# Sparsemax attention: a prefetch hint for VectorE's backward branch, at the head of each pass of its loop

## The chip, the cores and the metric

The kernel runs on one core of a Trainium2 chip. The time is device microseconds of that core for one execution of the whole program; lower is better. Three timed runs of the kernel before stand beside one profiled execution.

## The reference

Six blocks work on x, 32 batches of 100 rows of 256 numbers: a tanh attention, a masked cross-attention, a quantised linear layer, an attention with normed heads, a sparsemax cross-attention and a mixture of 32 experts. A layer norm of (x + block) follows the blocks. The change is in the fifth, which attends from x to a context of 361 rows with 16 heads of 16 numbers:

```
x = _layernorm(x + _L1_xattn_ref(x, ctx_1024, ctx_1024, ...))

def sparsemax(x):
    x = x - jnp.max(x, axis=-1, keepdims=True)
    zs = -jnp.sort(-x, axis=-1)
    cssv = jnp.cumsum(zs, axis=-1) - 1.0
    support = zs > cssv / rho                  # rho = 1, 2, ..., 361
    k = jnp.maximum(jnp.sum(support, axis=-1, keepdims=True), 1)
    tau = jnp.take_along_axis(cssv, k - 1, axis=-1) / k
    return jnp.clip(x - tau, 0.0)

scores = jnp.einsum('bhqd,bhkd->bhqk', qh, kh) * scale
attn = sparsemax(scores)
out = jnp.einsum('bhqk,bhkd->bhqd', attn, vh)      # then @ Wo + bo
```

## The kernel before

The six blocks are stages that run one after the other, with a barrier of all engines between them. `packed_sparse_attention` is the fifth. It takes the 32 batches in order. The 1600 rows of scores of a batch (16 heads by 100 queries) lie packed in 13 tiles of 128 rows by 361 columns, worked on as two groups of 7 and 6 tiles.

For each batch TensorE makes the projections and the scores, and ScalarE copies the scores out of PSUM (`copy_scores`, L2882). VectorE finds candidates for the largest entries of each row: `largest` (L3036) takes the 8 largest of each of 8 parts of a row. `bound` and `refine` (L3052 to L3089) make from them a lower bound for tau, with GpSimd's comparison (`compare`, L2631) in between; the negated bound is the tile `nt0`, written by L3089. ScalarE cuts the scores with it (`cut`, L2890). Then two Newton steps follow: VectorE counts (`number`, L3098), ScalarE sums (`excess`, L2898), and `update` (L3119 to L3130) makes the new value; the last one is `nu2` (L3128). GpSimd subtracts it (`probability`, L2641), TensorE transposes and multiplies with the values, ScalarE copies (`copy_turned`, L2916), and VectorE, GpSimd and the DMA queue finish with the residual, the norm and the store.

Each engine has its own program, an order written out by hand in a function `sequence(m, u)` for batch 2m + u, with semaphores between the engines. `passes` runs a `sequence`: batches 0 and 1 are written out in front, batches 2 to 29 are 14 passes (m = 1 to 14) of a loop whose body holds two batches, and the last two, with the rest of the work that lags behind, are written out again. `passes` is called by GpSimd, TensorE, ScalarE and VectorE; SyncE has a loop of its own.

`sequence` overlaps batches: for VectorE, the first thing in a body is the last `update` of the batch before (its first instruction is L3119) and the last thing is `refine` of the batch that follows (its last instruction is L3089). So from pass to pass VectorE goes from L3089 over the loop's closing compare and branch to L3119. Behind the stage the kernel reads a flag and jumps over a fallback version of the same block that isn't needed; the mixture of experts follows.

Of the kernel before, what the change touches and what calls it, by code (L numbers as in the profile page):

```python
# [26 lines left out]
B = 32  # L27
# [2340 lines left out]
def packed_sparse_attention(nc, x, cT, heads4, Wq, bq, Wk, bk, Wv, bv, WoS, bo, out, sum_max):  # L2368
# [20 lines left out]
    with ExitStack() as ctx:  # L2389
# [202 lines left out]
                sp.wait_ge(*stored[u].at(B // 2, 0))  # L2592
            sp.wait_ge(top_out, 16)

        def passes(eng, body):

            body(0, 0, behind=False)
            body(0, 1)
            with eng.Fori(1, B // 2 - 1) as m:
                body(m, 0)  # L2600
                body(m, 1)
            body(B // 2 - 1, 0, later=False)
            body(B // 2 - 1, 1, ahead=False, later=False)
            body(B // 2, 0, here=False, ahead=False, later=False)

        @block.gpsimd
        def _(pool):
# [75 lines left out]
            compare(0, 0, 0, 0)  # L2683
            compare(0, 0, 0, 1)
            passes(pool, sequence)

        @block.tensor
        def _(pe):
# [158 lines left out]
            for i in range(10):  # L2847
                scores(0, 0, i)
            passes(pe, sequence)

        @block.scalar
        def _(act):
# [56 lines left out]
            def copy_turned(m, u, q, t):  # L2909
                n = 2 * m + u  # L2910
                f = NK * q + t
                kn = KEYS[t][1]
                _, c0, cn = quad(q)
                act.wait_ge(*ov_done.at(n, 0))
                act.wait_ge(*tr_done.at(n, f + 1))
                act.activation(pT[0:kn, t, c0:c0 + cn], tr[f % 2][0:kn, 0:cn], ACT.Relu).then_inc(ca_done.sem, 1)  # L2916
# [85 lines left out]
            for i in range(7):  # L3002
                copy_scores(0, 0, i)
            passes(act, sequence)

        @block.vector
        def _(dve):
# [258 lines left out]
                refine(0, 0, 0, 0, first, j)  # L3266
            for j in range(7):
                refine(0, 0, 0, 1, first, j)
            passes(dve, sequence)
            dve.wait_ge(*worst_done.at(B, 0))  # L3270
            dve.tensor_reduce(top[:, :], worst[:, :], AX.X, ALU.max).then_inc(top_step, 1)

# [839 lines left out]
```

## Time and profile before

| | before |
|---|---|
| median of 3 runs | 4163.66 us (4158.6 to 4169.7) |
| span of the profiled execution | 4163.3 us |
| busy: TensorE / VectorE / ScalarE / GpSimd | 77% / 54% / 53% / 35% |
| the stage of the change | about 2116 to 3470 us of the span |

The busy shares are over all six stages. The page cuts the span in 40 slices of 104 us each, with a digit for the busy tenths of each engine; slices 21 to 33 are the sparsemax stage. A number on a waiting engine is idle time in front of an instruction, and the name behind the arrow is what ended it. "issue" stands for time in which the profile shows nothing that the engine waited for. Register, branch and wait instructions are carried out by an engine's sequencer and aren't counted as busy.

### The profile page before, as it was taken

Reading aid. Unit: us, or ns where it says so; the run is one execution under the profiler, and the core shown is the slowest. Engines: PE = TensorE matmul, PEld = TensorE weight load, DVE = VectorE, ACT = ScalarE, POOL = GpSimd, SP = SyncE. Lnnn points to the kernel's source line nnn. Section 1 sums busy time; section 2 is a strip of 40 time slices with the busy share of each in tenths; the row PEclk is TensorE's granted clock in tenths of the full one; section 3 lists DMA queues with packets and bytes.
Section 4 is the critical chain, followed back from the end, with each engine's and each line's share of the span. In section 5 each row is a group of like instructions: output and inputs, shape, how many; then the busy total and the mean of one; then the engine's idle time right before and its main releaser. Section 6 shows DMA issues by size and latency. Waiting matters only on the chain. (4 is left out here: it accounts for less than half of the span.)

```text
span 4163.3 us, 83513 instructions
## 1 busy us (share of the span) xinstructions
PE 3203.5 (77%) x21166; PEld 1978.6 (48%) x21166; DVE 2250.9 (54%) x10359; ACT 2196.6 (53%) x6653; POOL 1452.4 (35%) x2228
## 2 busy tenths in 40 slices
PE   7999998888888823888857777777777785687772
PEld 5666665566666622444424444444444444344441
DVE  1222222466666675666648888878887882211112
ACT  3433333466666601777738777777777782221110
POOL 1111111355555535555524444444443441110005
PEclk9999999899999966888858888887888775999996
DMA  1000000111111011000010000000000003206773
GB/s 61 20 12 12 14 14 10 56 37 38 36 37 35 26 38 48 21 22 22 21 39 15 18 17 17 20 16 18 16 18 16 18 8 128 77 31 207 225 228 110
DMA packets 111885, 189.45 MB, mean 46 GB/s; under 512 B 11150, under 2 KB 95886, under 8 KB 105550
## 3 DMA queue, kind: packets, MB, share of 16 engines
q1 hardware_dynamic: 102094, 166.32, 12.9%
q10 hardware_dynamic: 7200, 14.68, 0.9%
q0 software_dynamic: 2400, 6.56, 0.5%
q14 instruction: 151, 1.24, 0.1%
q8 instruction: 40, 0.66, 0.1%
HBM read 149.90 MB, written 37.62 MB: 45 GB/s over the span
## 5 line engine op out<-in xcount | busy, mean ns | idle before, releaser
L3036 DVE MAX8 sa_cand<-sa_s 128x8 f32<-128x45 f32 (+3 forms) x3328 | 405.6, 191 | 37.1 <-ACT sa_s L2882 30.9
L2765 PE MATMUL sa_tr<-sa_ident,sa_s 128*128 128x128 f32 (+3 forms) x1248 | 276.5, 339 | 187.5 <-POOL sa_s L2641 100.2
L852 ACT ACTIVATE ca_p<-ca_sm,ca_nb 100x361 f32<-100x361 f32 x512 | 301.9, 591 | 210.9 <-DVE ca_nb L936 209.9
L672 POOL TENSOR_SCALAR ca_p<-ca_p,ca_rec 100x361 f32<-100x361 f32 x512 | 286.8, 579 | 344.2 <-DVE ca_rec L950 343.9
L2641 POOL TENSOR_SCALAR sa_s<-sa_s,sa_unit,sa_nu 128x361 f32<-128x361 f32 (+1 forms) x416 | 261.4, 644 | 317.5 <-DVE sa_nu L3128 317.5
L2765 PEld LDWEIGHTS sa_tr<-sa_ident,sa_s 128*128 128x128 f32 (+3 forms) x1248 | 185.9, 179 | 284.9 <-issue 274.4
L2890 ACT ACTIVATE sa_s<-sa_s,sa_nt 128x361 f32<-128x361 f32 (+1 forms) x416 | 244.3, 592 | 94.1 <-DVE sa_nt L3089 94.1
L936 DVE CUSTOM_DVE_ANT_0 ca_sm<-ca_sc,ca_mb 100x361 f32<-100x361 f32 x512 | 252.3, 526 | 69.3 <-PE ca_sc L759 56.4
L2898 ACT ACTIVATE sa_spare_a<-sa_s,sa_nu 128x361 bf16<-128x361 f32 (+1 forms) x416 | 246.8, 594 | 69.5 <-DVE sa_nu L3130 69.3
L2631 POOL TENSOR_TENSOR sa_over<-sa_cand,sa_tc 128x280 f32<-128x280 f32 (+3 forms) x128 | 99.3, 776 | 453.2 <-DVE sa_tc L3055 277.6
L2751 PE MATMUL sa_sc<-sa_kT,sa_qm 32*128 32x361 f32 (+3 forms) x768 | 227.9, 522 | 20.5 <-ACT sa_s L2882 20.0
L2916 ACT ACTIVATE sa_pT<-sa_tr 128x512 f32<-128x512 f32 (+5 forms) x384 | 181.7, 497 | 103.6 <-PE sa_tr L2765 100.7
L770 PEld LDWEIGHTS ca_tr<-ca_ident,ca_p 100*128 100x128 f32 (+1 forms) x1536 | 171.9, 154 | 102.3 <-issue 73.5
L770 PE MATMUL ca_tr<-ca_ident,ca_p 100*128 100x100 f32 (+1 forms) x1536 | 208.8, 260 | 3.2 <-POOL ca_p L672 2.5
L3098 DVE TENSOR_SCALAR_CACHE_REDUCE sa_spare_d<-sa_s 128x361 bf16<-128x361 f32 (+1 forms) x416 | 202.9, 518 | 0.3 <-ACT sa_s L2890 0.3
L1628 ACT ACTIVATE na_p<-na_sm,na_nb 100x100 f32<-100x100 f32 x512 | 186.6, 370 | 22.3 <-DVE na_nb L1693 20.6
L2730 PE MATMUL sa_yo<-sa_wv,sa_cTs 128*128 128x256 f32 (+1 forms) x384 | 155.2, 544 | 50.8 <-DVE sa_vm L3025 50.7
L465 DVE TENSOR_TENSOR ta_vpre<-ta_proj,ta_bvs 100x512 f32<-100x512 f32 x64 | 44.3, 692 | 276.2 <-PE ta_proj L337 276.2
L2882 ACT ACTIVATE sa_s<-sa_sc 128x361 f32<-128x361 f32 (+1 forms) x416 | 178.1, 463 | 18.7 <-PE sa_sc L2751 14.2
L285 POOL TENSOR_SCALAR_AFFINE_SELECT ta_pT<-ta_pT 100x400 f32<-100x400 f32 x128 | 67.9, 542 | 318.6 <-ACT ta_pT L428 314.3
L1457 POOL TENSOR_TENSOR na_rs<-na_rs,na_half 100x32 f32<-100x32 f32 x32 | 174.5, 5453 | 2.7
L2751 PEld LDWEIGHTS sa_sc<-sa_kT,sa_qm 32*128 32x128 f32 (+3 forms) x768 | 83.1, 183 | 155.5 <-ACT sa_s L2882 92.6
(323 smaller groups left out, 7683.4 us busy)
## 6 DMA issues: line engine op xcount, KB each, us to landing
ea_we<-m_experts SPq DMA_DIRECT2D x40, 1024.0 KB, 6.4
ea_wd<-m_experts SPq DMA_DIRECT2D x40, 512.0 KB
ca_cTs<-cT SPq DMA_DIRECT2D x32, 361.0 KB
sa_cTs<-cT SPq DMA_DIRECT2D x32, 361.0 KB
rows_in<-me_zeros ACTq DMA_DIRECT2D x1, 7168.0 KB
ea_xe<-rows_in SPq DMA_DIRECT2D x40, 128.0 KB
rows_out<-ea_ye ACTq DMA_DIRECT2D x40, 128.0 KB
ca_ms<-mask SPq DMA_DIRECT2D x32, 141.0 KB
```

The lines of the kernel that those rows point to most:

```text
L672: ins = pool.tensor_scalar(p[:, r, j, :], p[:, r, j, :], rec[:, r, j:j + 1], 1.0, ALU.mult, ALU.mult)
L770: mm = pe.transpose(tr[f % 2][0:kn, j * S:(j + 1) * S], p[:, r, j, k0:k0 + kn], ident[0:S, 0:S])
L852: act.activation(p[:, r, j, :], sm[:, r % 2, j, :], ACT.Exp, bias=nb[:, r % 2, j:j + 1], scale=-1.0, accum_out=den[:, r, j:j + 1]).then_in ...
L936: dve.tensor_tensor_reduce(sm[:, r % 2, j, :], sc[j][0:S, 0:S2], mb[:, u, :], -1 / 4, 3e38, ALU.add, ALU.min, nb[:, r % 2, j:j + 1]).then_ ...
L1628: act.activation(p[:, r, j, :], sm[:, r, j, :], ACT.Exp, bias=nb[:, r, j:j + 1], scale=-1.0, accum_out=den[:, r, j:j + 1]).then_inc(exp_do ...
L2641: pool.tensor_scalar(s[0:rows, u, i, :], s[0:rows, u, i, :], unit[0:rows, :], nu2[0:rows, i:i + 1], ALU.mult, ALU.add).then_inc(p_done.sem, 1)
L2751: mm = pe.matmul(bank[0:rows, 0:S2], qm[hr, u, P * i:P * i + rows], kT[hr, u, i // 7, :], start=True, stop=True)
L2765: mm = pe.transpose(tr[f % 2][0:kn, c0:c0 + rows], s[0:rows, u, i, k0:k0 + kn], ident[0:rows, 0:rows])
L2890: act.activation(s[0:rows, u, i, :], s[0:rows, u, i, :], ACT.Relu, bias=nt0[0:rows, i:i + 1], accum_out=total[0:rows, i:i + 1]).then_inc(r ...
L2898: ins = act.activation(spare_a[0:rows, i, :], s[0:rows, u, i, :], ACT.Relu, bias=nu1[0:rows, i:i + 1], accum_out=total[0:rows, i:i + 1])
L3036: ins = dve.max(cand[0:rows, i, q, :], s[0:rows, u, i, PART[q]:PART[q + 1]])
L3098: ins = dve.tensor_scalar(spare_d[0:rows, i, :], s[0:rows, u, i, :], u1[0:rows, i:i + 1] if step else 0.0, 0.0, ALU.is_gt, ALU.add, accum_ ...
```

## The change

`passes` gets an argument `hint`. Its loop is opened by the general `nc.Fori` with the one engine named, instead of the engine's own `Fori`, so that `hint_back_edge` can be given. [...] VectorE's call sets it; the other three callers don't. Nothing else differs.

```diff
-        def passes(eng, body):
+        def passes(eng, body, hint=False):
 
             body(0, 0, behind=False)
             body(0, 1)
-            with eng.Fori(1, B // 2 - 1) as m:
+            with nc.Fori(1, B // 2 - 1, engines=bass.OrderedEngineSet([eng.engine]), hint_back_edge=hint) as m:
                 body(m, 0)
                 body(m, 1)
             body(B // 2 - 1, 0, later=False)
...
-            passes(dve, sequence)
+            passes(dve, sequence, hint=True)
```

## Rows read from the trace of the kernel before

**Rows 1.** The page: busy time of each engine, and two engines' slices.

```profile
PE 3203.5 (77%) x21166; PEld 1978.6 (48%) x21166; DVE 2250.9 (54%) x10359; ACT 2196.6 (53%) x6653; POOL 1452.4 (35%) x2228
...
DVE  1222222466666675666648888878887882211112
ACT  3433333466666601777738777777777782221110
```

**Rows 2.** VectorE's waits, 2100 to 3450 us: total, times, longest.

```profile
DVE sa_count L3119 <- issue: 51.9, 14, 4.2
DVE sa_over L3065 <- POOL sa_over L2631: 51.4, 98, 1.1
DVE sa_cand L3036 <- ACT sa_s L2882: 30.9, 1, 30.9
...
DVE sa_spare_d L3098 <- ACT sa_s L2890: 0.3, 1, 0.3
```

**Rows 3.** VectorE's timeline at backward branches: start, length, [idle before <-releaser].

```profile
2312.21 0.17 DVE L3089 TENSOR_TENSOR sa_nt<-sa_low 128x7 f32<-128x7 f32 x1 [0.36 <-DVE sa_low L3086]
2316.27 0.17 DVE L3119 TENSOR_SCALAR sa_count<-sa_signs 128x4 f32<-128x4 f32 x1 [3.89 <-issue]
...
3057.55 0.17 DVE L3119 TENSOR_SCALAR sa_count<-sa_signs 128x4 f32<-128x4 f32 x1 [4.20 <-issue]
...
3222.22 0.17 DVE L3119 TENSOR_SCALAR sa_count<-sa_signs 128x4 f32<-128x4 f32 x1 [3.85 <-issue]
...
3304.55 0.17 DVE L3119 TENSOR_SCALAR sa_count<-sa_signs 128x4 f32<-128x4 f32 x1 [3.97 <-issue]
```

**Rows 4.** The same timeline at the loop's entry and at its exit.

```profile
2233.99 0.17 DVE L3119 TENSOR_SCALAR sa_count<-sa_signs 128x4 f32<-128x4 f32 x1 [0.20 <-issue]
...
3382.74 0.17 DVE L3089 TENSOR_TENSOR sa_nt<-sa_low 128x7 f32<-128x7 f32 x1 [0.36 <-DVE sa_low L3086]
3383.02 0.17 DVE L3119 TENSOR_SCALAR sa_count<-sa_signs 128x4 f32<-128x4 f32 x1
```

**Rows 5.** VectorE's timeline behind taken branches of two earlier stages' loops.

```profile
886.31 0.54 DVE L936 CUSTOM_DVE_ANT_0 ca_sm<-ca_sc,ca_mb 100x361 f32<-100x361 f32 x1 [0.30 <-issue]
...
1734.73 0.26 DVE L1693 CUSTOM_DVE_ANT_0 na_sm<-na_sc,na_cm 100x100 f32<-100x100 f32 x1 [0.36 <-PE na_sc L1525]
```

**Rows 6.** Busy time by stretch: window, us, engines' busy (xinstructions), clock, DMA.

```profile
2233.99:2312.49 78.50, 63.14 (x405) 36.85 (x404) 67.90 (x390) 64.25 (x199) 33.74 (x50) 0.83 0.07 19
2316.27:2394.67 78.40, 61.89 (x397) 36.29 (x397) 67.91 (x390) 59.82 (x186) 33.73 (x50) 0.78 0.06 16
2316.27:2398.54 82.27, 65.27 (x406) 37.65 (x406) 67.91 (x391) 63.69 (x199) 33.73 (x50) 0.79 0.06 17
3304.55:3382.91 78.36, 62.82 (x402) 36.20 (x402) 67.88 (x390) 60.09 (x187) 33.74 (x50) 0.80 0.05 15
```

**Rows 7.** Instruction queue: 2312.4 to 2316.2, 2316.3 to 2394.6, 2116 to 3383 us.

```profile
q14 instruction: 2, 0.02, 1.4%
...
q14 instruction: 5, 0.04, 0.2%
...
q14 instruction: 106, 0.87, 0.2%
```

**Rows 8.** ScalarE's timeline in three places, and ScalarE's and GpSimd's waits in the stage.

```profile
2309.92 0.59 ACT L2898 ACTIVATE sa_spare_a<-sa_s,sa_nu 64x361 bf16<-64x361 f32 x1
...
2310.50 1.17 ACT L2882 ACTIVATE sa_s<-sa_sc 128x361 f32<-128x361 f32 x3
...
2321.30 0.60 ACT L2916 ACTIVATE sa_pT<-sa_tr 128x512 f32<-128x512 f32 x1 [3.66 <-PE sa_tr L2765]
...
ACT sa_s L2890 <- DVE sa_nt L3089: 94.1, 59, 12.2
...
POOL sa_s L2641 <- DVE sa_nu L3128: 313.1, 63, 7.3
```

**Rows 9.** The end of the stage: ScalarE's and VectorE's last waits for each other.

```profile
3440.53 0.60 ACT L2890 ACTIVATE sa_s<-sa_s,sa_nt 128x361 f32<-128x361 f32 x1 [2.92 <-DVE sa_nt L3089]
...
3453.97 0.17 DVE L3119 TENSOR_SCALAR sa_count<-sa_signs 128x4 f32<-128x4 f32 x1 [5.58 <-ACT sa_spare_a L2898]
```

## The prediction

> **What bounds the kernel now.** I read the busy shares and the slices first [rows 1]. No engine is full over the whole span, so the kernel is a row of stages with different limits, and the change touches one of them: the sparsemax stage, from about 2116 to 3470 us, where VectorE's slices read 7 and 8. The share of the span says little here; what counts is which engine the others wait for within this stage. So the second view is VectorE's waits in it [rows 2]. It shows what is nearly a solo: over 1270 us VectorE waits 30.9 us once at the start, 51.4 us in 98 short pieces for GpSimd's comparisons (which VectorE itself has just asked for, so a piece of its own chain), and for ScalarE 0.3 us. The largest entry is another kind: 51.9 us in 14 pieces in front of one line, L3119, with "issue" as the releaser, which means that no semaphore that the profile shows was late.
>
> The timeline puts these pieces in place [rows 3]. L3089 is the last instruction of the loop body, L3119 the first engine instruction of the next pass. Thirteen times the engine stands 3.85 to 4.20 us between them, every 82.3 us (2316.27 to 2398.54 is one pass by [rows 6]). The loop runs m = 1 to 14, so it takes its backward branch 13 times. The fourteenth piece is the 0.20 us at the loop's entry [rows 4]. The thirteen together are 51.9 - 0.2 = 51.7 us, a mean of 3.98 us. Where the same pair of instructions stands at the loop's exit, where the branch is not taken, L3119 starts at 3383.02, 0.11 us after L3089 has ended (3382.74 + 0.17) [rows 4]. So the stall belongs to the taken branch, not to the work on either side.
>
> The instruction queue says what it is made of [rows 7]. In the 3.8 us after a branch two instruction transfers are made; in the other 78.3 us of a pass five are. With seven a pass, and 106 over the stage, the code of this loop is read from memory again in each pass, with VectorE standing during the first two. That the queue's entries are VectorE's is my inference: they fall on its branches. ScalarE's loop turns around at about the same time without a gap: L2898, the last of its body, starts at 2309.92 and L2882, the first of the next pass, at 2310.50 with no idle time shown [rows 8]. ScalarE has 199 engine instructions in a pass and VectorE 391 [rows 6], each beside the waits and counter steps that the source adds, so the longer body is the one that stalls.
>
> [...]
>
> **The change, part by part.** No engine instruction, wait, transfer or order changes. `passes` opens its loop through `nc.Fori` with the one engine instead of `eng.Fori`: the same registers and the same compare and branch, so nothing for the four callers that don't hint. For VectorE it adds one sequencer instruction at the head of each pass that names the closing branch.
>
> 1. *The stall that goes.* The trace of before has no hinted branch, so I bound what is left. A branch whose target is already there costs, in VectorE's two other attention loops, gaps of 0.30 and 0.36 us in front of the first instruction [rows 5]. The sparsemax loop's head has register work of its own: 0.20 us at the entry without a branch [rows 4]. The lower bound is the entry's 0.20, the upper one the sum 0.20 + 0.36 = 0.56; I take 0.5, since both costs are real and in series (the sequencer does them while the engine is already empty). 3.98 - 0.5 = 3.48 us an edge, times 13 = 45.2 us. With the bounds: 13 x 3.42 = 44.5 to 13 x 3.78 = 49.1 us.
> 2. *The hint itself.* Unpriced in this trace. The nearest row: at the exit, the branch, the register work and the wait in front of L3119 fit into 0.11 us of idle engine [rows 4], so one more sequencer instruction is between 0 and 0.1 us; I take 0.05, times 14 = 0.7 us. A gain is excluded, it does no work.
> 3. *The exit.* Today the code behind the loop is there when the branch falls through (0.11 us). With the loop's head fetched in its place, the last pass could pay one fetch: 0 to 3.98 us, the price of a missing line here. The instruction queue's regular order (a transfer for each stretch of code ahead of its use) makes me take the whole 3.9 us, once.
> 4. *Is all of it on the path?* The stall-free stretches of the same trace answer this. From 2233.99 to 2312.49, the first pass, entered without a stall and after two stall-free bodies, is 78.50 us; the passes behind a stall are 78.40 and 78.36 us from head to tail [rows 6]. VectorE's busy time is 67.9 us in each. So the 4 us during which the others catch up give VectorE nothing back, and their absence in the first pass costs it nothing. ScalarE stays ahead: it waits 94.1 us in 59 pieces for L3089 alone, and GpSimd waits 313.1 us for L3128 [rows 8]. In the first half-pass behind a stall ScalarE stands 3.66 us for transposes that hang on VectorE's late L3128 [rows 8]; that wait will shrink with the stall. What is late next is VectorE's own chain again, at 78.4 + 0.5 us a pass. ScalarE's 63.7 us of 82.3 become 63.7 of 78.9, 81%.
> 5. *The end of the stage.* At 3440.53 ScalarE still waits 2.92 us for VectorE, only at 3453.97 does VectorE wait for ScalarE [rows 9]. So a microsecond won in the loop reaches the stage's end, and the next stage starts behind a barrier: it moves up whole.
>
> Sum: -45.2 + 0.7 + 3.9 = -40.6 us.
>
> **The time.** The profiled execution's span is 4163.3 us, the median of three timed runs 4163.66 (4158.6 to 4169.7). What lies around the span is within the runs' own spread, so the sum is taken off the median: 4163.7 - 40.6 = 4123.1 us (4119.2 if the exit is free). About 0.3%, 12.5 us, is what a measurement of this kernel can tell from no change.
>
> **The rivals.**
>
> *The hint does not reach the fetch (chance 0.09).* It stands at the head of a pass and the branch comes 78 us and five transfers later [rows 7]; if it acts only at once, or not at all, the block it brought has been overwritten. For it: the code goes round the store completely in every pass, or there would be no transfers. Against it: nothing in the trace. The time is 4163.7 + 0.7 = 4164.4 us.
>
> [...]
>
> *It helps in part (0.07).* Two transfers stand in each stall [rows 7]. If the hint brings only one in time and the other half stays, 13 x 1.99 = 25.9 us are won less 0.7 and 3.9: 4142 us. The same size results if ScalarE or TensorE turns out to need 80 us a pass: (82.3 - 80) x 13 = 30 us, 4134 us. Against the second: no wait of VectorE for either engine in four successive stall-free half-passes up to 2312.
>
> *Slower (0.05).* The hint may take the place of the sequential transfer while the pass runs: the store holds the loop's head from early on, and the other blocks lose their lead. VectorE's body crosses into newly fetched code five times a pass [rows 7]; each crossing without its lead costs up to 3.98 us. One new miss a pass cancels the gain (the result is about 4164); from the second one on it is a loss: 14 x 3.98 = 55.7 us, 4164 + 56 = 4220 us. Against it: a fetch takes under 4 us and a stretch between two transfers lasts about 78.3 / 5 = 15.7 us, so one place less would still leave time for each.
>
> **How the numbers follow.** The hint works as summed: 0.79. Its own range: 4163.7 - 49.1 = 4114.6 (exit free, least left) to 4163.7 - 44.5 + 1.4 + 3.9 = 4124.5, and 5 us either way for the spread of the runs: 4109.6 to 4129.5. To hold 8 in 10 the range reaches up over the partial cases, to 4148, and down to 4108. Faster by over 0.3% takes the first case and the partial one: 0.86. Same: 0.09. Slower: 0.05.
>
> **What the profile after would show.** Step 1: L3119's thirteen "issue" entries at 0.3 to 0.6 us instead of 3.98, and a distance between passes of 78.7 to 79.0 us. Step 3: one gap of 3 to 4 us in VectorE at the fall-through, or within the next hundred instructions. Step 4: VectorE's waits for ScalarE and TensorE still near zero in the stage, GpSimd's and ScalarE's waits for VectorE smaller, and the time of a pass from head to tail unchanged at 78.4. The rivals: thirteen entries unchanged near 3.9 (no effect), near 2 (half), or new "issue" entries inside the body, at other lines (slower). The forecast is wrong if a new ScalarE or TensorE releaser appears in VectorE's list with more than a few us, or if the stage shortens and a later stage grows by the shift of its code.

## The result, and the profile after

The kernel with the hint takes 4148.8 us in the median of 4 runs (4141.5 to 4150.2), the kernel before 4166.5 us (4158.6 to 4169.7). The ratio is 0.9958, with a 95% interval of 0.9944 to 0.9973: faster by 17.5 us, 11 to 23. The forecast was 40.6 us, so the direction was right and the size more than twice too large.

| | before | after |
|---|---|---|
| span of the profiled execution | 4163.3 us | 4148.4 us |
| VectorE idle before L3119, each of 13 backward branches | 3.98 us (3.85 to 4.20) | 2.54 us (2.46 to 2.71) |
| one pass, L3119 to L3119, mean of 12 | 82.36 us | 80.91 us |
| instruction transfers in the stage | 106 | 93 |

VectorE's waits in the stage, with the sum, the number and the longest of each. They answer [rows 2]:

```profile
DVE sa_over L3065 <- POOL sa_over L2631: 51.5, 98, 1.1
DVE sa_count L3119 <- issue: 36.2, 16, 2.7
DVE sa_cand L3036 <- ACT sa_s L2882: 31.9, 2, 31.1
...
DVE sa_nt L3089 <- DVE sa_low L3086: 5.4, 14, 0.4
...
DVE sa_spare_d L3098 <- ACT sa_s L2890: 0.2, 1, 0.2
```

The stall of 51.9 us has become 36.2, and nothing in the loop has taken its place: there is no new releaser, and ScalarE's cut (L2890) still holds VectorE up for 0.2 us. Two waits of the stage's end, 14.7 us at L3139 and 6.2 us at L3119, have moved into this window; before they stand behind 3450 us with 14.6 and 5.6 us. The timeline of VectorE at a backward branch and behind the loop's exit, start and length in front; it answers [rows 3, 4]:

```profile
2388.64 0.17 DVE L3089 TENSOR_TENSOR sa_nt<-sa_low 128x7 f32<-128x7 f32 x1 [0.38 <-DVE sa_low L3086]
2391.30 0.17 DVE L3119 TENSOR_SCALAR sa_count<-sa_signs 128x4 f32<-128x4 f32 x1 [2.49 <-issue]
...
3359.82 0.17 DVE L3119 TENSOR_SCALAR sa_count<-sa_signs 128x4 f32<-128x4 f32 x1
...
3381.66 0.17 DVE L3119 TENSOR_SCALAR sa_count<-sa_signs 128x4 f32<-128x4 f32 x1 [2.58 <-issue]
```

At the exit itself nothing is lost (3359.82), but 22 us on, at the next L3119 in the code behind the loop, there is a stall of 2.58 us that the kernel before did not have: the exit's price. The instruction queue, between a branch and L3119 (2388.9 to 2391.2 us), in the pass between (2310.4 to 2388.6), and over the stage (2116 to 3360), against [rows 7]:

```profile
q14 instruction: 1, 0.01, 1.1%
...
q14 instruction: 5, 0.04, 0.2%
...
q14 instruction: 93, 0.76, 0.2%
```

One of the two transfers in each stall is gone, 13 over the stage; one is left. The busy time by stretch shows that the pass itself didn't change, as against [rows 6] (window, length, then busy time of TensorE, its weight loads, VectorE, ScalarE, GpSimd):

```profile
2310.42:2388.81 78.39, 63.21 (x402) 36.98 (x402) 67.83 (x390) 61.65 (x190) 33.74 (x50) 0.80 0.05 16
2310.42:2391.30 80.88, 64.36 (x406) 37.66 (x406) 67.83 (x390) 64.11 (x199) 33.74 (x50) 0.81 0.06 17
```

78.39 us from head to tail, against 78.40. The account: 13 x (3.98 - 2.54) = 18.7 us won, 2.6 lost behind the exit, 16.1. From the first L3119 to the last, the stage has shrunk by 15.2 us (1277.8 to 1262.7). That the span has shrunk by nearly the same, 14.9, is partly luck: what lies ahead of the stage took 5.0 us less in this execution and what lies behind it 5.3 us more. The run with the same code positions and no hint (below) has 2172.0 and 707.4 us there, against 2171.1 and 714.6 with the hint, so the shift of the code did not make the later part longer; the difference stays unexplained.

### The profile page after: what moved, and what is told of

Read it like the earlier page. It is cut to its first block and busy times, and to the rows that moved or that the text cites. A ratio compares the mean times of both kernels' runs of the same rounds, so it can differ in the third digit from the quotient of the medians.

```text
span 4148.4 us, 83527 instructions
## 1 busy us (share of the span) xinstructions
PE 3210.2 (77%) x21166; PEld 1978.6 (48%) x21166; DVE 2249.8 (54%) x10359; ACT 2198.6 (53%) x6653; POOL 1452.8 (35%) x2228
## 3 DMA queue, kind: packets, MB, share of 16 engines
q14 instruction: 139, 1.14, 0.1%
## 5 line engine op out<-in xcount | busy, mean ns | idle before, releaser
L3036 DVE MAX8 sa_cand<-sa_s 128x8 f32<-128x45 f32 (+3 forms) x3328 | 406.0, 192 | 38.9 <-ACT sa_s L2882 31.9
L2641 POOL TENSOR_SCALAR sa_s<-sa_s,sa_unit,sa_nu 128x361 f32<-128x361 f32 (+1 forms) x416 | 261.5, 646 | 302.8 <-DVE sa_nu L3128 302.8
L2890 ACT ACTIVATE sa_s<-sa_s,sa_nt 128x361 f32<-128x361 f32 (+1 forms) x416 | 244.1, 591 | 95.5 <-DVE sa_nt L3089 95.5
```

The source lines that it names most:

```text
L2641: pool.tensor_scalar(s[0:rows, u, i, :], s[0:rows, u, i, :], unit[0:rows, :], nu2[0:rows, i:i + 1], ALU.mult, ALU.add).then_inc(p_done.sem, 1)
L2890: act.activation(s[0:rows, u, i, :], s[0:rows, u, i, :], ACT.Relu, bias=nt0[0:rows, i:i + 1], accum_out=total[0:rows, i:i + 1]).then_inc(r ...
L3036: ins = dve.max(cand[0:rows, i, q, :], s[0:rows, u, i, PART[q]:PART[q + 1]])
```

## The question that is left

Why is one transfer of two still made with the engine standing? Three theories.

- **A.** The hint brings one piece of code and the head of the loop needs two.
- **B.** The code is fetched in pieces, one piece ahead: entering a piece sets off the transfer of the next. The hint makes the branch's target the next piece when the branch's own piece is entered. The time that it hides is then the time from that entry to the branch, and in this kernel the branch happens to stand at the very start of a piece.
- **C.** The hint does nothing, and the shift of the code by one instruction made the difference.

The trace after has something for B. A transfer carries 8 KB (0.76 MB in 93). Beside the engine's instructions the trace records the sequencer's own, 628 records a pass together; the transfers of a pass begin after about 6, 115, 249, 367 and 504 of them, some 128 apart, and the next step is the branch itself. And a pause marks the spot: L3089, two instructions in front of the branch, waits 0.36 to 0.38 us for L3086 in each pass, before and after [rows 3, 4], though the same pair at the end of the body's first half runs without an idle entry (0.15 us between the two).

The step seen here is 8 KB and about 128 records (109 to 137), so in what follows a piece is 128 slots by the measurement.

## Experiments

Each is the changed kernel with the edit shown. `head_slot` is an argument of the loop that puts its first instruction on a chosen slot of a block of 256 in VectorE's program, by padding in front that a branch jumps over. The body keeps its length, so the branch moves with the head. Where a single run is named, its time alone says little (the kernel before spreads over 22 us in 13 runs on one chip) and the reading rests on the stall in the trace, which repeats 13 times.

**The step without the hint.**

```diff
-            with nc.Fori(1, B // 2 - 1, engines=..., hint_back_edge=hint) as m:
-                body(m, 0)
+            with nc.Fori(1, B // 2 - 1, engines=...) as m:
+                step and eng.sem_inc(turns, 1); body(m, 0)
...
-            passes(dve, sequence, hint=True)
+            passes(dve, sequence, step=True)
```

> The hint is taken away and one harmless counter step stands in its place, so the loop's code is as long and lies where it does with the hint. If the shift by one instruction is what shortened the stall (theory C), L3119 stands about 2.5 us behind each backward branch, as with the hint, with one instruction transfer in it. If the hint did it (theories A and B), the stall is back at 3.9 to 4.0 us with two transfers, and the span is some 15 us above that of the changed kernel.

The stall is back. VectorE's waits between 2300 and 3330 us:

```profile
DVE sa_count L3119 <- issue: 51.7, 13, 4.2
```

3.98 us an edge, two transfers in each, and 4160.4 us in one run, 10 us more in the span than the changed kernel where some 15 were expected. C is out: the hint did it.

**The loop at slot 0, with and without the hint.**

```diff
-        def passes(eng, body, hint=False):
+        def passes(eng, body, hint=False, slot={}):
...
-            with nc.Fori(1, B // 2 - 1, engines=..., hint_back_edge=hint) as m:
+            with nc.Fori(1, B // 2 - 1, engines=..., hint_back_edge=hint, head_slot=slot) as m:
...
-            passes(dve, sequence, hint=True)
+            passes(dve, sequence, hint=True, slot={dve.engine: 0})
```

> The hint stays, and the loop's first instruction is placed on the first slot of a 256-instruction block of VectorE's program. The body has 628 recorded instructions a pass, so the closing branch then lies at 627 - 512 = 115 in a block, far from both ends of a 128-instruction piece. Theory B (the stall that is left comes from the branch standing at the very start of a piece, whose entry sets off one more transfer that the jump waits for): the stall falls to 0.3 to 0.6 us, 13 x 2.0 = 26 us less than the changed kernel, a ratio to before of about 0.990. Theory A (the hint fetches one piece only and the second is always missing): 2.5 us again and the changed kernel's time.

> The same place without the hint; the body is one instruction shorter. Theories A and B: a stall of about 4 us a pass with two transfers, the time of before. If the place alone removed the stall, L3119 would stand under 1 us.

The edit without the hint has `hint=False` and the same slot. With the hint, VectorE's timeline at two backward branches in a row:

```profile
2479.72 0.17 DVE L3119 TENSOR_SCALAR sa_count<-sa_signs 128x4 f32<-128x4 f32 x1 [0.79 <-issue]
2558.41 0.17 DVE L3119 TENSOR_SCALAR sa_count<-sa_signs 128x4 f32<-128x4 f32 x1 [0.79 <-issue]
```

0.79 us instead of 2.54, and a pass of 78.66 us. The kernel takes 4119.1 us (4110.8 to 4131.1) against 4158.9 for the kernel before on the same chip, a ratio of 0.9893 (0.9866 to 0.9920). Without the hint at the same place, L3119 stands 3.4 us behind each branch (44.1 us in 13), a pass is 81.17 us, and one run took 4152.8 us. So neither the place nor the hint alone brings it. The instruction queue from 2330 to 3300 us, some 12 passes, with the hint and without:

```profile
q14 instruction: 62, 0.51, 0.2%
```

```profile
q14 instruction: 72, 0.59, 0.2%
```

The trace's transfers, one by one, are five a pass with the hint, and none between branch and L3119: the target's starts 16.1 us ahead of the branch. So the hint has the target fetched ahead at this place. A is out: no second piece is waited for. Without the hint there are six, and one of them in each stall. Two were expected there and a stall of about 4 us; the miss speaks for B. At the natural place the branch's piece has just been entered, and the transfer which that sets off (it starts 0.5 us behind the branch) stands in front of the target's (1.7 to 2.1 us behind). At slot 0 that one was made 16 us earlier, and the target's starts 1.0 to 1.7 us behind the branch. The level with the hint was expected at 0.3 to 0.6 us and is 0.79, and the place costs something of its own: the jump over the padding at the loop's entry costs one stall of 3.60 us, with two instruction transfers that start 0.42 and 1.14 us behind it (3.41 us and again two at slot 12, but 0.50 us and one at slots 24 and 64); behind the exit there is one of 2.34 us.

**Slot 64, then 12, 17 and 24.** The same edit with other numbers.

> The hint with the loop's first instruction on slot 64: the branch lies at 64 + 627 - 640 = 51 of a piece of 128, with 51 instructions (some 6 us) behind its start. Theory B: 0.3 to 0.6 us as at slot 0, since a transfer set off at the piece's start has landed by then. Theory A: 2.5 us.

> The hint, with the loop's first instruction on slot 12 of a block of VectorE's program. Counting the 628 records of a pass as slots, the closing branch then is 12 + 627 = 639, the last slot of the fifth 128-instruction piece, and the piece is entered some 16 us before the branch. Theory B (the loop's head is fetched when the branch's own piece is entered, so the distance between that entry and the branch decides): L3119 stands 0.8 us behind the branch, as at slots 0 and 64, five transfers a pass. Theory D (it depends on where the loop's head lies, and a head at slot 12 to 17 is badly placed): 2.5 us, as in the changed kernel.

> The same with slot 17, five instructions later: the branch is 17 + 627 = 644, the fifth slot of the sixth piece, entered 0.2 us before the branch. Theory B: 2.4 to 2.7 us at L3119, six transfers a pass, the changed kernel's own pattern; against slot 12 about 13 x 1.7 = 22 us longer. Theory D: no difference to slot 12.

> Slot 24: the branch is 24 + 627 = 651, the twelfth slot of its piece. In the trace of the kernel at slot 0 the eleven records in front of the branch take about 1.2 us, so under theory B a transfer set off there has a lead of 1.2 us instead of 0.2 us: L3119 stands 1.4 to 1.7 us behind the branch, between the two other levels. If the hint worked all or nothing, it would be 0.8 or 2.5 us.

Theory D, tested along with B, is that the place of the loop's head matters and not that of the branch. In the order 64, 12, 17, 24, one backward branch each:

```profile
2478.22 0.17 DVE L3119 TENSOR_SCALAR sa_count<-sa_signs 128x4 f32<-128x4 f32 x1 [0.79 <-issue]
```

```profile
2473.04 0.17 DVE L3119 TENSOR_SCALAR sa_count<-sa_signs 128x4 f32<-128x4 f32 x1 [0.76 <-issue]
```

```profile
2561.77 0.17 DVE L3119 TENSOR_SCALAR sa_count<-sa_signs 128x4 f32<-128x4 f32 x1 [2.48 <-issue]
```

```profile
2468.65 0.17 DVE L3119 TENSOR_SCALAR sa_count<-sa_signs 128x4 f32<-128x4 f32 x1 [1.70 <-issue]
```

| slot of the head | slots from the start of the branch's piece to the branch | time from that entry to the branch | start of the target's transfer, from the branch | idle before L3119 | pass | transfers a pass |
|---|---|---|---|---|---|---|
| 12 | 127 | some 17 us | 16.6 us ahead | 0.76 us | 78.62 us | 5 |
| 0 | 115 | some 16 us | 16.1 us ahead | 0.79 us | 78.66 us | 5 |
| 64 | 51 | some 9 us | 8.4 us ahead | 0.80 us | 78.99 us | 6 |
| 24 | 11 | 1.0 to 1.4 us | 0.3 us ahead | 1.75 us | 79.69 us | 6 |
| 17 | 4 | 0.3 to 0.6 us | 0.5 us behind | 2.57 us | 80.94 us | 6 |
| the changed kernel | 4 | 0.3 to 0.6 us | 0.5 us behind | 2.54 us | 80.91 us | 6 |

The idle times, the passes and the transfers' starts are means over the loop.

From 12 to 17, five instructions, the branch moves from the last slot of one piece to the fifth of the next, and the stall goes from 0.76 to 2.57 us. The timed runs agree: 4126.7 us at slot 12 (ratio 0.9911, 0.9889 to 0.9934), 4150.9 us at slot 17 (0.9962, 0.9945 to 0.9978), 24 us apart, where 22 were expected. Slot 17 is the changed kernel again in everything seen: the same stall, the same pass, a ratio of 0.9962 beside 0.9958. Its trace has no jump over padding at the loop's entry, as slots 0, 12, 24 and 64 have, so nothing had to be padded: the head stood on slot 17 already, and this run confirms the count of slots rather than a new place. Slot 24 has a little more lead and a part of the gain: the target's transfer starts 0.79 us earlier than at slot 17, and the stall is 0.82 us shorter. Slots 24 and 64 took 4131.9 and 4133.3 us, one run each. B foresaw the levels of slots 12 and 17 (0.8, 2.4 to 2.7); at slot 24 it gave 1.4 to 1.7, and most branches have 1.70, the mean 1.75. Slot 64, like slot 0, was expected at 0.3 to 0.6. D had slots 12 and 17 alike, and is out in that form. As the body's length was never varied, head and branch moved together; that it is the branch's piece that counts rests on when the transfers start.

The exit tests the count of slots once more. If the last pass, too, fetches the head in place of the piece behind the branch's, then the code behind the loop must stall where that piece begins, by the slots 1, 13, 77, 117 and 124 records behind the branch for heads at 12, 0, 64, 24 and 17. In the traces the late record is the 1st, 13th, 77th, 117th and 124th, with 2.88, 2.34, 2.23, 2.80 and 2.58 us of idle engine. At slots 12 and 24:

```profile
3339.96 0.17 DVE L3119 TENSOR_SCALAR sa_count<-sa_signs 128x4 f32<-128x4 f32 x1 [2.88 <-issue]
```

```profile
3364.68 0.17 DVE L3078 TENSOR_TENSOR sa_tc<-sa_tc,sa_shift 128x6 f32<-128x6 f32 x1 [2.80 <-issue]
```

The loops without a hint, and the one with the late hint below, have no such stall.

The pauses inside the pass follow the pieces too. The waits of VectorE at slot 17 and at slot 24:

```profile
DVE sa_nt L3089 <- DVE sa_low L3086: 5.0, 13, 0.4
```

```profile
DVE sa_tc L3078 <- DVE sa_shift L3075: 3.7, 13, 0.3
```

At slot 17 the piece begins in front of L3089, at slot 24 seven instructions earlier, and the pause of 0.3 to 0.4 us has moved from L3089 to L3078 with it (elsewhere the step in front of either is 0.15 us). At slot 12 neither is in the list.

**The hint directly in front of the branch, at slot 0.** The loop is opened by a copy of the library's, with the hint's place marked behind the counter's step instead of at the head:

```diff
+            yield nc.snap(registers, min_val=start, max_val=end - 1)
+            nc.regs_alu(registers, registers, 1, op=mybir.AluOpType.add)
+            place = nc.engines[eng.engine].mark_branch_hint_location()
+            nc.engines[eng.engine].br_lt(registers, end, on_true=..., on_false=...).branch_hint(place)
```

> The loop at slot 0 as before, but the hint stands directly in front of the closing branch instead of at the head of the pass, 115 instructions after the branch's piece was entered. If the hint only tells what is to be fetched at the next entry of a piece, it comes too late: L3119 stands 3.3 to 3.6 us behind the branch, as in the kernel without a hint at slot 0 (3.4 us). If it sets off a transfer by itself, the stall is that of one transfer, 2.5 us or less.

```profile
2406.66 0.17 DVE L3119 TENSOR_SCALAR sa_count<-sa_signs 128x4 f32<-128x4 f32 x1 [3.12 <-issue]
2488.41 0.17 DVE L3119 TENSOR_SCALAR sa_count<-sa_signs 128x4 f32<-128x4 f32 x1 [3.93 <-issue]
```

3.59 us in the mean, 4161.2 us in one run: no better than without a hint (3.4 us). The mean is as expected, the scatter (3.1 to 4.0) was not. The hint stands 0.07 us in front of the branch, so the stall alone would not show a transfer that it sets off. The exit does, where the hint is passed too: no transfer starts between 16.2 us before the last branch and 2.0 us behind it, as without a hint (16.1 and 2.0), and the code behind the loop does not stall. At this place, behind the entry of the branch's piece, the hint is lost; it does not fetch by itself.

**The hint alone, where there is no stall.** The kernel before, with the hint in the cross-attention's loop of VectorE (L652):

```diff
-            with eng.Fori(1, B // 2 - 1) as m:
+            with nc.Fori(1, B // 2 - 1, engines=..., hint_back_edge=hint) as m:
...
-            passes(dve, sequence)
+            passes(dve, sequence, hint=True)
```

> The kernel before, with the hint in VectorE's loop of the second stage's cross-attention instead (L652, 224 records a pass, whose branch has no stall to lose): it prices the hint by itself. Behind its 13 backward branches the first engine instruction (L936) stands 0.30 us in the trace of before. If a hinted branch costs what the sequencer's records at slot 0 of the sparsemax loop say, 0.24 us more for the branch and 0.07 us for the hint, the gap grows to about 0.6 us. If the hint is as cheap as the 0.05 us of the prediction, it stays under 0.4 us. The sparsemax stage has its stalls of 3.9 us as before.

```profile
886.38 0.54 DVE L936 CUSTOM_DVE_ANT_0 ca_sm<-ca_sc,ca_mb 100x361 f32<-100x361 f32 x1 [0.33 <-issue]
```

0.33 us where [rows 5] have 0.30. The expectation of 0.6 us fell: the hint costs 0.03 us of idle engine when the code is there. The kernel took 4157.4 us in one run, beside one of 4167.3 for the kernel before, too few to tell them apart. So the 0.79 us at slot 0 is not the hint's price. It is what this branch costs when the hint has brought its target in: the sequencer's next record begins 0.46 us behind the branch there, and 0.20 to 0.27 us in the short loop, during whose passes no instruction transfer is made at all. What it does in between, no record shows. The 0.2 us between the two are of the size of the pause at the start of a piece; that they are the same thing was not tested.

## Why the prediction was wrong

**What bounds the kernel: right.** The stall belonged to the taken branch, it was a fetch (L3119 starts 2.2 us behind the start of the stall's second transfer), and VectorE set the stage's pace. In all runs the time of a pass followed the stall: 82.36 us with 3.98 of stall, 80.91 with 2.54, 78.66 with 0.79 (by up to 0.6 us it went down further), and no other engine took over, not even at 78.6 us a pass.

**Step 1, the stall that goes: the term that was mis-sized.** It stood at 13 x 3.48 = 45.2 us and measured 13 x 1.44 = 18.7. That a hint has the target fetched ahead at all was the prediction's own estimate, which no row of before shows; the transfer that starts 16.1 us ahead of the branch at slot 0 does. The step bounded what is left of a stall by branches whose target is there, 0.20 to 0.56 us, and so took for granted that the hint gives the fetch enough time. That depends on how far the branch stands behind the start of its piece of code, and here it is 4 slots, 0.3 to 0.6 us. L3119 starts some 2.1 us behind the start of its target's transfer (2.13 us in the changed kernel, 2.15 at slot 17, 2.11 at slot 24), and that transfer starts only 0.5 us behind the branch. Signs of it were in the trace before. L3089 pauses for 0.36 us in front of the branch in each pass [rows 3, 4], which the prediction passes over, and of the two transfers in a stall [rows 7] the first starts 0.5 us behind the branch and the second 1.7 to 2.1. Even with a good place, what is left is 0.76 to 0.79 us, above the bound of 0.56: a target that the hint brought in was dearer here than one in a short loop. With it the term would be 13 x 3.2 = 41.5 us, and the runs at slots 0 and 12 have it.

**Step 2, the hint itself: right.** 0.05 us was taken, 0.03 us measured.

**Step 3, the exit: right in kind, smaller.** 3.9 us taken, 2.6 measured, at the 124th record behind the branch. The place follows from B, as the five placements show: the piece behind the branch's own was skipped for the loop's head, and is missed when the code arrives there.

**Steps 4 and 5, the path: right for the stage.** 15.2 us of the 16.1 arrived at the end of the stage; the 14.9 in the span hold two changes of 5 us elsewhere that cancel. GpSimd's wait for L3128 became smaller as foreseen (313.1 to 302.8 us), ScalarE's for L3089 did not (94.1 to 95.5).

**The rivals.** The partial one came true in its first form, one transfer of two left: it was priced at 13 x 1.99 - 4.6 = 21.3 us, 4142, with a chance of 0.07. It assumed that half the transfers is half the stall, 1.99 us won of 3.98; measured was 1.44. *No effect* was refuted by the run without the hint, *slower* by the pass's unchanged 78.4 us. The prediction's sum for *slower* doesn't close: one new miss in each of 14 passes is 55.7 us, more than the 40.6 us of gain, and gives 4179 us, not 4164.

## What to carry to other kernels

This loop of some 600 instructions on VectorE paid 3.4 to 4.0 us for each backward branch, and nearly all that a hint took off it reached the end of the stage, because VectorE is the engine that others wait for; look for "issue" idle in front of the first instruction of its body. A hint at the head of the pass removed 3.2 us of it where the branch stands well behind the start of its 128-slot piece of code (9 us or more), 2.2 us at some 1.2 us, and 1.4 us where it stands at its start. If L3119 can't start before 2.1 us behind its transfer, a lead of about 2 us should be enough; that is an estimate from these starts and stalls, and no run stands there. The loop's place has to be set with the hint, and looked at again when the body changes by an instruction. Best here were slots 0 and 12 (4119 us, 1.07% below before on its chip, and 4127 us, 0.89% below), which their intervals don't tell apart, though a jump over padding into the loop cost a stall of 3.4 to 3.6 us once.

## What the runs showed of the hardware

- Entering a new piece of code cost VectorE a pause of 0.1 to 0.25 us on top of an ordinary chain step at two lines (L3089 0.38 instead of 0.15 us, L3078 0.28 instead of 0.15). The pass without its stall is 77.86 us at slots 0 and 12 against 82.36 - 3.98 = 78.38 in the kernel before; two pauses of the kernel before, at L3089 and in front of an L3036 (0.26 us), are gone at slot 12. I had not expected that the place of the code moves the pass itself.
- An accumulator's read-out counts as an instruction in the code's length: the slots came out right (the branch in the last slot of a piece at slot 12 and 4 behind the start at slot 17, and the five stalls behind the exit) only with the 36 read-outs of a pass counted in its 628.
- Without a hint the stall depends on the place as well: 3.98 us at the natural place with two transfers in it, 3.4 us at slot 0 with one. In both, L3119 starts 2.2 to 2.3 us behind the start of the last of them; what the place changes is when that one starts.
